# Last two attention layers: the two quads of heads share one 128-row tile, merged by GpSimd, before one output product

## The chip, the cores and the metric

The kernel runs on the 8 cores of one Trainium2 chip. Each core works on two of the 16 images and no core waits for another. The metric is the device time in microseconds of the slowest core. Engines are named as in the profile: PE (TensorE matmul), PEld (its weight load), DVE (VectorE), ACT (ScalarE), POOL (GpSimd), SP (SyncE, which here only issues transfers).

## The reference, cut to what matters

Four attention layers follow one another on images of 128 channels by 1024 positions. The last two have 8 heads of 16 channels; all four keep the full 1024 by 1024 scores of each head. Layer 2, cut:

```
Q, K, V = xt @ Wq + bq, xt @ Wk + bk, xt @ Wv + bv       # xt: 1024 positions x 128 channels
A = softmax(einsum('bhqd,bhkd->bhqk', Qh, Kh) / sqrt(16))
Y = einsum('bhqk,bhkd->bhqd', A, Vh)                      # back to 1024 x 128
out = xt + Y @ Wo + bo
```

Layer 3 is the same with a group norm in front (32 groups), and a projection `w_proj` with bias behind. Layers 0 and 1 (1 head of 128 channels, 4 heads of 32) are not touched by the change.

## The kernel before, in words

**Turns.** A core has two slots (images) and four layers, so eight turns: turn 0 is layer 0 of image 0, turn 1 layer 0 of image 1, and so on to turn 7, layer 3 of image 1. In each turn the attention of one image and layer runs on all engines, and beside it, cut into numbered steps, runs all that comes between the layers for the other image (`enter`): finishing the mix of its last layer, norm, projections, splitting of q and k, and the first 48 maximum tiles. Turns 4 and 5 are layer 2, turns 6 and 7 layer 3. The steps are dealt out evenly over the points of a turn by `Alongside`; the order of every engine's instructions is so fixed by hand, and semaphores only hold it together.

**A turn of layer 2 or 3.** 8 heads are two quads of four. A unit is a quad and a half (512) of the queries, so there are four units of 16 score tiles. For each tile PE writes scores (4 strips of 32 columns at once, `strips`), ACT takes the exponential into a ring (`probs`), and PE multiplies by the values (`mix23`) into `mix_ps`, which ACT copies to `y`. In the same stretch PE writes 128 maximum tiles for the next turn into the side banks of PSUM, of which there are three, and DVE reduces each of them over its 512 columns (line 1512). DVE takes its instructions in order, so whatever stands between two reductions holds up the side banks, and PE behind them.

**Where the sums are.** The values stand in `v_pad`, 32 columns a head: 16 of values, a one in column 16, and zeros. So strip h of a product holds the head's 16 channels in rows 32h to 32h+15, the sum of its exponentials in row 32h+16, and zeros. `y` has one block of 1024 columns for each quad.

**The finish of a mix** (`finish_mix`, three times: in turn 5 for layer 2 of image 0, in turn 6 for layer 2 of image 1, in turn 7 for layer 3 of image 0). SP moves the rows of sums of both quads to the tile `den`, 128 by 64. DVE inverts them and splits the inverse in three bf16 parts (`invert`, lines 1459 to 1467: five small instructions, each waiting for the one before). SP moves the parts to 12 rows for each quad (`inv_rows`). PE spreads them to 128 rows by a product with `pick_b` (`spread_inverse`), once for each quad and half, so four times; ACT copies each to `xn`, POOL multiplies `y` by it (line 1101). Then PE makes the output product (`out_project`): for each half of the columns one product for each quad, added up in a side bank, and DVE adds the residual (line 1481). The finish of layer 3 of image 1, at the very end, takes another way and is not touched.

Of the kernel before, what the change touches and what calls it, by code (L numbers as in the profile page):

```python
# [128 lines left out]
def idle(n):  # L129

    for _ in range(n):
        yield
# [60 lines left out]
FINISHED = ["inv0", "inv1", "inv2", "inv3", "out0", "out1"]  # L193
# [17 lines left out]
ACT_READS = {"q0", "q1", "k0", "k1", "fc2", "gate0", "gate1", "inv0", "inv1", "inv2", "inv3"}  # L211
# [57 lines left out]
def build(nc, x, p, out):  # L269

    with ExitStack() as ctx:
# [41 lines left out]
        inv_rows = [qp["h"][0:12, :], kp["h"][0:12, :]]  # L313
# [22 lines left out]
        for n, width in WEIGHTS.items():  # L336
# [10 lines left out]
        ident_b, pick_b = sb("ident_b", [128, 128], BF16), sb("pick_b", [12, 128], BF16)  # L347
# [33 lines left out]
            rows_landed=16, den_landed=16, inv_ready=1, inv_landed=16, pooled_ready=1, gain_ready=1, vec_did=1,  # L381
# [47 lines left out]
        def _(pe):  # L429
# [109 lines left out]
            def out_project(key, s, weights, scaled):  # L539
# [49 lines left out]
            def finish_mix(key, s, layer):  # L589
                yield from idle(1 + DENOM_STEPS)  # L590
                yield from spread_inverse(key, pick_b[:, :], 4)
                yield from out_project(key, s, [w_out[layer][:, g, :] for g in range(QUADS)], 4)
# [154 lines left out]

            def mix23(s, i):

                n, u, c = tile_0[0] + i, i // 16, i // 2 % CH  # L750
                pe.wait_ge(S["probs_ready"], t["probs_ready"].value(n + 1))
                bank_free(c)
                for h in range(4):
                    ins = pe.matmul(mix_ps[32 * h:32 * h + 32, :], v_pad[s][:, c, 4 * (u // 2) + h, :],  # L754
                                    probs[:, (n - 1 + h // 2) % RING, HALVES[h % 2]], start=c == 0, stop=c == CH - 1,
                                    tile_position=(0, 32 * h))
# [129 lines left out]
        def _(sp):  # L886
# [10 lines left out]

            sp.wait_ge(S["ones_ready"], 1)
# [62 lines left out]
            def denominators(s):  # L961
# [3 lines left out]
                moves = [(y[s][16:128:32, N * g:N * g + N], slice(64 * g, 64 * g + 64), inv_rows[g]) for g in range(QUADS)]  # L965
# [83 lines left out]
        def _(pool):  # L1049
# [45 lines left out]

            def scale_mix(key, s, count):

                for i in range(count):
                    yield
                    pool.wait_ge(S["beside_taken"], t["beside_taken"].value(USE[key, f"inv{i}"]))  # L1100
                    pool.tensor_tensor(y[s][:, bank(i)], y[s][:, bank(i)], xn[:, HALVES[i % 2]], ALU.mult).then_inc(S["scaled"], 1)  # L1101
# [72 lines left out]
        def _(act):  # L1174
# [54 lines left out]
            def spread_inverse(key, s, count):  # L1229


                for i in range(count):
                    act.wait_ge(S["beside_full"], full.value(USE[key, f"inv{i}"]))
                    if i >= 2:
                        act.wait_ge(S["scaled"], t["scaled"].value(t["scaled"].n + i - 1))
                    act.activation(xn[:, HALVES[i % 2]], beside_at[key, f"inv{i}"], ACT.Copy).then_inc(S["beside_taken"], 1)  # L1236
                    yield from idle(SCALE_STEPS)
                t["scaled"].n += count

            def finish_mix(key, s):  # L1240
                yield from idle(1 + DENOM_STEPS)
                yield from spread_inverse(key, s, 4)
                yield from idle(OUT_STEPS)
# [125 lines left out]
        def _(vec):  # L1369
# [10 lines left out]
            def setup():  # L1380
# [4 lines left out]
                vec.tensor_copy(pick_b[:, :], w["pick"][0:12, :])  # L1385
# [352 lines left out]
```

## Time and profile before

| | |
|---|---|
| median of 3 runs | 650.73 us (648.55, 650.73, 719.73) |
| the profiled execution | 647.6 us |
| span of its slowest core (core 4) | 645.8 us |
| spans of all cores | 642.0 to 645.8 us |
| PE busy | 587.1 us, 91% |
| DVE busy | 499.8 us, 77% |
| ACT busy | 424.7 us, 66% |
| POOL busy | 75.9 us, 12% |
| turns 5, 6, 7 by the last copies of a mix | about 344 to 446, 446 to 548, 548 to 636 us |

The busy share is an average over very different stages. What a change is worth in a turn is read from the instructions in order of time there: which engine has no gaps, and what ends the gaps of the others.

### The profile page before, as it was taken

How to read it: one execution, taken by the hardware profiler on the slowest of the kernel's cores; microseconds unless marked ns; L12 is line 12 of the kernel's file. 1: busy time of each engine (PE TensorE's matmuls, PEld its weight loads, DVE VectorE, ACT ScalarE, POOL GpSimd, SP SyncE). 2: the span in 40 equal slices, each digit the busy share in tenths (PEclk: the TensorE clock that was granted, in tenths of full speed). 3: DMA queues.
4: the chain of work that ended last, by engine and by line, in shares of the span. 5: the costliest groups of instructions: out<-in, count | busy, mean ns of one | idle time of the engine just before them, and what ended most of it. 6: DMA issues, size and time to landing. Idle time of an engine off the chain costs nothing.

```text
span 645.8 us, 15315 instructions; the slowest of 8 cores (642.0 to 645.8 us)
## 1 busy us (share of the span) xinstructions
PE 587.1 (91%) x6571; PEld 247.0 (38%) x6571; DVE 499.8 (77%) x915; ACT 424.7 (66%) x546; POOL 75.9 (12%) x82
## 2 busy tenths in 40 slices
PE   4879999997888778999999999999999999999996
PEld 3545455342332222543333334343334343333432
DVE  3472445877679996889999788999887999999571
ACT  2464365787785335697776668676668776777782
POOL 3000030022060000041000304000302300001100
PEclk9999999998987779999999999999999999999998
DMA  5000025015071000062000004400001700000000
GB/s 164 0 2 1 1 97 164 0 66 195 1 163 36 2 2 1 3 146 56 2 2 8 3 1 99 102 3 5 6 2 32 168 3 3 3 8 3 2 35 33
DMA packets 12552, 26.10 MB, mean 40 GB/s; under 512 B 2980, under 2 KB 3236, under 8 KB 12356
## 3 DMA queue, kind: packets, MB, share of 16 engines
q1 hardware_dynamic: 12196, 25.04, 14.4%
q8 instruction: 52, 0.85, 0.6%
q10 hardware_dynamic: 288, 0.08, 0.1%
q14 instruction: 16, 0.13, 0.1%
HBM read 2.65 MB, written 1.05 MB: 6 GB/s over the span
## 4 chain that ended last, share of the span: by engine, by line
PE 67%; DVE 16%; issue 7%; ACT 5%; POOL 3%; DMA 2%; ACTq 0%; DVEq 0%; POOLq 0%
PE side_ps L471 21%; PE mix_ps L754 14%; PE score_ps L471 14%; DVE row_max L1512 8%; PE side_ps L476 3%; PE mix_ps L722 3%; PE score_ps L683 2%; PE score_ps L679 2%; DVE probs L1648 2%; PE mix_ps L743 2%; ACT probs L1336 1%; ACT probs L1330 1%; PE side_ps L722 1%; PE side_ps L708 1%; DMA k_wide<-k_low 1%
## 5 line engine op out<-in xcount | busy, mean ns | idle before, releaser
L1512 DVE TENSOR_REDUCE row_max<-side_ps 128x1 f32<-128x512 f32 x489 | 306.5, 681 | 32.3 <-PE side_ps L471 29.5
L1336 ACT ACTIVATE probs<-score_ps 128x1024 f32<-128x1024 f32 x256 | 249.4, 1021 | 84.6 <-PE score_ps L471 84.4
L471 PE MATMUL side_ps<-k_wide,q_wide 96*32 96x512 bf16 x1956 | 193.8, 384 | 8.1 <-DVE row_max L1512 5.3
L471 PE MATMUL score_ps<-q_wide,k_wide 98*32 98x512 bf16 x2048 | 178.6, 379 | 3.0 <-ACT probs L1336 2.8
L754 PE MATMUL mix_ps<-probs,v_pad 128*32 128x512 f32 x1024 | 132.8, 592 | 0.8 <-ACT probs L1336 0.8
L1330 ACT ACTIVATE probs<-probs,row_shift 128x1024 f32<-128x1024 f32 x68 | 77.9, 1146 | 54.4 <-DVE probs L1648 54.1
L1648 DVE TENSOR_SCALAR_CACHE_REDUCE probs<-score_ps 128x1024 f32<-128x1024 f32 x68 | 82.4, 1217 | 25.3 <-PE score_ps L683 14.7
L471 PEld LDWEIGHTS side_ps<-k_wide,q_wide 96*32 96x32 bf16 x1956 | 53.2, 95 | 112.2 <-DVE row_max L1512 51.5
L471 PEld LDWEIGHTS score_ps<-q_wide,k_wide 98*32 98x32 bf16 x2048 | 57.7, 97 | 79.4 <-issue 34.1
L683 PE MATMUL score_ps<-k_wide,q_wide 128*128 128x512 f32 x128 | 55.9, 518 | 13.0 <-DVE probs L1648 10.4
L754 PEld LDWEIGHTS mix_ps<-probs,v_pad 128*32 128x32 f32 x1024 | 32.3, 110 | 23.6 <-ACT probs L1336 3.5
L683 PEld LDWEIGHTS score_ps<-k_wide,q_wide 128*128 128x128 f32 x128 | 22.5, 205 | 48.9 <-DVE probs L1648 27.0
L1101 POOL TENSOR_TENSOR y_all<-y_all,xn 128x512 f32<-128x512 f32 x12 | 15.3, 1276 | 211.8 <-ACT xn L1236 211.8
L679 PE MATMUL score_ps<-k,q 128*128 128x512 f32 x64 | 30.5, 598 | 0.1
L743 PE MATMUL mix_ps<-probs,v_scaled 128*32 128x512 f32 x104 | 21.8, 738 | 3.3 <-POOL v_scaled L1142 3.3
L1623 DVE RECIPROCAL row_inv<-row_sum 128x1 f32<-128x1 f32 x16 | 2.6, 163 | 28.4 <-ACT probs L1330 28.4
L471 PE MATMUL side_ps<-y_all,weights_sb 128*32 128x512 f32 x168 | 21.8, 617 | 1.9 <-ACT y_all L1304 1.1
L722 PE MATMUL mix_ps<-probs,v_full 128*128 128x512 f32 x48 | 21.7, 592 | 0.0
L708 PE MATMUL side_ps<-weights_sb,probs 128*128 128x128 f32 x128 | 17.9, 274 | 4.2 <-ACT probs L1313 3.0
L1142 POOL TENSOR_TENSOR v_scaled<-v_full,row_inv 128x128 f32<-128x128 f32 x16 | 6.4, 400 | 122.2 <-DVE row_inv L1630 122.2
L708 PEld LDWEIGHTS side_ps<-weights_sb,probs 128*128 128x128 f32 x128 | 15.0, 142 | 14.1 <-issue 12.8
L1330 ACT ACTIVATE y_all<-y_all,row_shift 128x1024 f32<-128x1024 f32 x12 | 13.8, 1147 | 8.5 <-DVE y_all L1648 8.3
(168 smaller groups left out, 502.6 us busy)
## 6 DMA issues: line engine op xcount, KB each, us to landing
q_wide<-q_high SPq DMA_DIRECT2D x20, 256.0 KB
k_wide<-k_high SPq DMA_DIRECT2D x20, 256.0 KB
q_wide<-q_high SPq DMA_DIRECT2D x4, 512.0 KB
k_wide<-k_high SPq DMA_DIRECT2D x4, 512.0 KB
q_wide<-q SPq DMA_DIRECT2D x4, 512.0 KB
k_wide<-k SPq DMA_DIRECT2D x4, 512.0 KB
weights_sb<-weights SPq DMA_DIRECT2D x1, 1168.0 KB, 11.5
x_in<-x SPq DMA_DIRECT2D x2, 512.0 KB, 7.5
```

Source lines behind the costliest of these rows:

```text
L471: ins = pe.matmul(tile[rows, :], left[:, rows], right, start=start, stop=stop, tile_position=(0, 32 * strip))
L476: return pe.matmul(tile[:, :], left, right, start=start, stop=stop)
L679: ins = pe.matmul(tile[:, HALVES[j]], q[s][:, chunk(i)], k[s][:, HALVES[j]], start=True, stop=True)
L683: ins = pe.matmul(tile[:, HALVES[j]], q_wide[s][0:L1_ROWS, h, chunk(c)], k_wide[s][0:L1_ROWS, h, HALVES[j]], start=True, stop=True)
L708: ins = pe.transpose(pair_ps[:, chunk(c)], probs[:, i, chunk(c)], w["ident"])
L722: ins = pe.matmul((held_mix[0] if held else mix_ps)[:, :], v_full[s][:, c, :], held_rows[:, :, chunk(c)] if held else probs[:, 4 * u:4 * u ...
L743: ins = pe.matmul([mix_ps, side[0]][j][cols, :], v_scaled[:, c % 2, cols], ring(first + h)[:, HALVES[j]], start=c == 0, stop=c == CH - 1, ...
L754: ins = pe.matmul(mix_ps[32 * h:32 * h + 32, :], v_pad[s][:, c, 4 * (u // 2) + h, :], probs[:, (n - 1 + h // 2) % RING, HALVES[h % 2]], st ...
L1330: act.activation(ring(n), ring(n), ACT.Exp, bias=row_shift[:, i % RING:i % RING + 1], scale=-1.0, accum_out=row_sum[:, i // 4 % 2, i % 4:i ...
L1336: act.activation(probs[:, n % RING, :], score_ps[n % 2][:, :], ACT.Exp, scale=SCALE[layer]).then_inc(S["probs_ready"], 1)
L1512: vec.tensor_reduce(row_max[s][:, i:i + 1], tile[:, :], AX.X, ALU.max).then_inc(S["max_taken"], 1)
L1648: vec.tensor_scalar(ring(n), score_ps[0 if lone(turn, i) else n % 2][:, :], -SCALE[0] if layer == 0 else -1.0, None, ALU.mult, ALU.min, ac ...
```

## The change

A strip of the second quad is taken 16 columns earlier from `v_pad`: it then begins with the one and the zeros of the head before, and has its own head's values in its last 16 columns. So in `y` the second quad has its sums in rows 32h and its channels in rows 32h+16 to 32h+31, where the first quad has sums and zeros. When the rows of sums have been moved out (`den_landed`), POOL multiplies each half of each quad by a column of ones and zeros that keeps its 16 rows (`of_quad`), and adds the second to the first (`merge_quads`): six instructions of 128 by 512. From there one tile holds all 8 heads: the inverses come from 24 rows by one product for each half, ACT copies and POOL scales twice, not four times, and the output product has one weight matrix (`w_both`). The last turn keeps the old strips. At the start SP loads `w_both` in 16 small transfers of 16 rows and DVE builds `pick_b` and `of_quad`; the second half of `pick_b` is a transfer more.

The core of the diff:

```
-                t["inv_landed"].n += 3 * (count // 2)
+                t["inv_landed"].n += 3 * QUADS
                 pe.wait_ge(S["inv_landed"], t["inv_landed"].so_far())
+                yield from idle(SCALE_STEPS * 2)
                 for i in range(count):
                     beside = use_beside(key, f"inv{i}")
-                    tiling(key)(beside, pick, inv_rows[i // 2][0:pick.shape[0], HALVES[i % 2]]).then_inc(S["beside_full"], 1)
+                    tiling(key)(beside, pick, inv_rows[:, HALVES[i]]).then_inc(S["beside_full"], 1)
...
-                    for g, weight in enumerate(weights):
-                        ins = tiling(key)(beside, weight, y[s][:, N * g + half.start:N * g + half.stop], g == 0,
-                                          g == len(weights) - 1)
-                    ins.then_inc(S["beside_full"], 1)
+                    tiling(key)(beside, weight, y[s][:, half]).then_inc(S["beside_full"], 1)
...
+            def value_strip(s, c, head, last):
+                first = 32 * head - (0 if last else DIM[2] * (head // 4))
+                return v_pad[s][:, c, :, :].rearrange("p h d -> p (h d)")[:, first:first + 32]
...
+            def merge_quads(s):
+                first, second = (y[s][:, N * g:N * g + N] for g in range(QUADS))
+                t["den_landed"].n += QUADS
+                pool.wait_ge(S["den_landed"], t["den_landed"].so_far())
+                for half in HALVES:
+                    for g, quad in enumerate((first, second)):
+                        pool.tensor_tensor(quad[:, half], quad[:, half], of_quad[:, g:g + 1].broadcast_to([128, HALF]), ALU.mult).then_inc(S["merged"], 1)
+                    t["merged"].n += 2
+                    yield from idle(3)
+                pool.wait_ge(S["merged"], t["merged"].so_far())
+                for half in HALVES:
+                    pool.tensor_tensor(first[:, half], first[:, half], second[:, half], ALU.add).then_inc(S["merged"], 1)
+                    yield from idle(2)
+                t["merged"].n += 2
...
             def finish_mix(key, s):
-                yield from idle(1 + DENOM_STEPS)
-                yield from scale_mix(key, s, 4)
+                yield from idle(6)
+                pool.wait_ge(S["pick_ready"], 2 + QUADS)
+                yield from merge_quads(s)
+                yield from idle(1 + DENOM_STEPS + SCALE_STEPS * 2 - 16)
+                yield from scale_mix(key, s, 2)
                 yield from idle(OUT_STEPS)
```

On POOL, at the finish in turn 6 (the square brackets name the semaphores that a row waits for), there stood four multiplications by the inverse, of which the first waits for ACT:

```order
L1101 TENSOR_TENSOR y_all<-y_all,xn 128x512 [waits beside_taken] x4
```

and now stand eight instructions, six of them ahead of the first inverse:

```order
L1123 TENSOR_TENSOR y_all<-y_all,of_quad 128x512 [waits den_landed,pick_ready]
L1123 TENSOR_TENSOR y_all<-y_all,of_quad 128x512 x3
L1128 TENSOR_TENSOR y_all<-y_all 128x512 [waits merged]
L1128 TENSOR_TENSOR y_all<-y_all 128x512
L1139 TENSOR_TENSOR y_all<-y_all,xn 128x512 [waits beside_taken,merged]
L1139 TENSOR_TENSOR y_all<-y_all,xn 128x512 [waits beside_taken]
```

The first four need only the sums to be moved out (`den_landed`), for which DVE's inversion waits too.

On PE in turn 5 the first two of the four spreads (`pick_b`) stood between scores, maximum tiles (`side_ps<-k_wide,q_wide`) and a mix like this:

```order
L471 MATMUL score_ps<-q_wide,k_wide 32x512 x8
L471 MATMUL side_ps<-q_high,pick_b 32x512 x4
L471 MATMUL side_ps<-k_wide,q_wide 32x512 x4
L471 MATMUL score_ps<-q_wide,k_wide 32x512 x4
L471 MATMUL side_ps<-k_wide,q_wide 32x512 x4
L754 MATMUL mix_ps<-probs,v_pad 32x512 x4
L471 MATMUL side_ps<-q_high,pick_b 32x512 x4
```

and now the same piece has none, the two that are left standing where the third and the fourth stood:

```order
L475 MATMUL score_ps<-q_wide,k_wide 32x512 x8
L475 MATMUL side_ps<-k_wide,q_wide 32x512 x4
L475 MATMUL score_ps<-q_wide,k_wide 32x512 x4
L475 MATMUL side_ps<-k_wide,q_wide 32x512 x4
L763 MATMUL mix_ps<-probs,v_pad 32x512 x4
```

A little later on PE, the output product of a half and what stands behind it was this

```order
L471 MATMUL side_ps<-y_all,weights_sb 32x512 x8
L471 MATMUL side_ps<-k_wide,q_wide 32x512 x4
L471 MATMUL score_ps<-q_wide,k_wide 32x512 x8
L471 MATMUL side_ps<-k_wide,q_wide 32x512 x4
L471 MATMUL score_ps<-q_wide,k_wide 32x512 x4
L471 MATMUL side_ps<-y_all,weights_sb 32x512 x8
```

and is now this, at the same point of the turn and with half the strips:

```order
L475 MATMUL side_ps<-y_all,w_both 32x512 x4
L475 MATMUL side_ps<-k_wide,q_wide 32x512 x4
L475 MATMUL score_ps<-q_wide,k_wide 32x512 x8
L475 MATMUL side_ps<-k_wide,q_wide 32x512 x4
L475 MATMUL score_ps<-q_wide,k_wide 32x512 x4
L475 MATMUL side_ps<-y_all,w_both 32x512 x4
```

DVE's instructions in the finish, the five of the inversion among them, are the same and in the same order.

## Rows read from the trace of the kernel before

**Rows 1.** The page: the span.

```profile
span 645.8 us, 15315 instructions; the slowest of 8 cores (642.0 to 645.8 us)
```

**Rows 2.** By stretch: length, busy PE, PEld, DVE, ACT, POOL; granted clock; DMA.

```profile
344.00:446.00 102.00, 98.28 (x1471) 38.17 (x1467) 90.69 (x164) 73.06 (x84) 14.75 (x13) 1.00 0.15 34
...
548.00:590.00 42.00, 40.76 (x616) 15.75 (x612) 40.81 (x75) 31.02 (x33) 0.00 (x0) 1.00 0.02 5
590.00:646.00 56.00, 49.09 (x616) 19.66 (x604) 29.01 (x35) 34.68 (x40) 5.12 (x4) 0.97 0.06 20
```

**Rows 3.** Chain of waits, turn 5: start us, us, what (fp32 strips count double).

```profile
355.71 0.65 PE side_ps L471 x8
...
358.54 0.22 PE side_ps L471 x4
...
364.95 1.94 PE side_ps L471 x20
```

**Rows 4.** PE in order of time, turn 5, just behind the inversion.

```profile
350.76 0.40 PE L471 MATMUL side_ps<-k_wide,q_wide 96*32 96x512 bf16 x4 [0.61 <-DVE row_max L1512]
```

**Rows 5.** DVE in order of time, turn 5: inversion, reductions beside POOL and after an output product.

```profile
348.58 0.54 DVE L1459 RECIPROCAL inv<-den 128x64 f32<-128x64 f32 x1
349.16 0.20 DVE L1461 CAST inv_parts<-inv 128x64 bf16<-128x64 f32 x1
...
349.88 0.23 DVE L1467 TENSOR_TENSOR inv_parts<-inv,inv_parts 128x64 bf16<-128x64 f32 x1
350.02 6.16 DVE L1512 TENSOR_REDUCE row_max<-side_ps 128x1 f32<-128x512 f32 x10
...
362.49 3.06 DVE L1512 TENSOR_REDUCE row_max<-side_ps 128x1 f32<-128x512 f32 x5
366.94 0.69 DVE L1512 TENSOR_REDUCE row_max<-side_ps 128x1 f32<-128x512 f32 x1 [1.39 <-PE side_ps L471]
```

**Rows 6.** POOL in order of time: a pair back to back, the last scaling of turn 5.

```profile
145.22 2.51 POOL L1089 TENSOR_TENSOR k<-k,k_high 128x512 f32<-128x512 f32 x2 [1.36 <-DVE k_high L1437]
...
362.19 1.28 POOL L1101 TENSOR_TENSOR y_all<-y_all,xn 128x512 f32<-128x512 f32 x1 [0.30 <-ACT xn L1236]
```

**Rows 7.** Transfers: issues of the sums, turns 5 and 7; the page's landing of another.

```profile
344.85 1.23 SPq L967 DMA_DIRECT2D den<-y_all  x2
...
564.05 1.21 SPq L967 DMA_DIRECT2D den<-y_all  x2
...
out_image<-xs SPq DMA_DIRECT2D x4, 256.0 KB, 2.3
```

**Rows 8.** One cast of DVE (line 1449) in three turns, POOL's work beside it.

```profile
290.44 0.69 DVE L1449 CAST k_high<-k 128x1024 bf16<-128x1024 f32 x1
...
401.20 1.69 DVE L1449 CAST k_high<-k 128x1024 bf16<-128x1024 f32 x1
...
401.14 1.19 POOL L1078 TENSOR_TENSOR q_low<-q,q_high 128x512 bf16<-128x512 f32 x1
...
185.75 0.87 DVE L1449 CAST k_high<-k 128x1024 bf16<-128x1024 f32 x1 [0.52 <-POOL k L1071]
...
186.03 1.61 POOL L1076 TENSOR_TENSOR q_low<-q,q_high 128x512 bf16<-128x512 f32 x1
```

**Rows 9.** DVE in order of time, turn 7: reductions without a gap, the inversion.

```profile
563.25 8.77 DVE L1512 TENSOR_REDUCE row_max<-side_ps 128x1 f32<-128x512 f32 x14
571.94 0.55 DVE L1459 RECIPROCAL inv<-den 128x64 f32<-128x64 f32 x1
```

**Rows 10.** PE near the end, and PE's clock in the window that follows.

```profile
634.30 1.06 PE L754 MATMUL mix_ps<-probs,v_pad 128*32 128x512 f32 x8 [0.75 <-ACT probs L1336]
636.09 1.37 PE L774 MATMUL side_ps<-weights_sb,y_all 128*128 128x4 f32 x8 [0.72 <-ACT y_all L1306]
...
636.00:640.00 4.00, 3.91 (x36) 2.52 (x40) 0.26 (x1) 0.03 (x1) 0.00 (x0) 0.58 0.00 0
```

**Rows 11.** DVE in order of time at the start, behind its casts of the setup.

```profile
22.39 0.29 DVE L1388 TENSOR_TENSOR worked_out<-columns_sb,side_ps 128x1 f32<-128x1 f32 x3 [6.68 <-PE side_ps L440]
```

More of the change, by code:

```diff
@@ L346, in build @@
         v0_turned, v0_out = sb("v0_turned", [C, C]), sb("v0_out", [C, C])
-        ident_b, pick_b = sb("ident_b", [128, 128], BF16), sb("pick_b", [12, 128], BF16)
+        ident_b, pick_b = sb("ident_b", [128, 128], BF16), sb("pick_b", [24, 128], BF16)
+        pick_all = sb("pick_all", [12, 128], BF16)
+        by_head = lambda tile: tile.rearrange("p (h d) -> p h d", h=4)
+        of_quad = sb("of_quad", [128, QUADS])
+        w_both = {layer: sb(f"w_both{layer}", [C, C]) for layer in (2, 3)}
         power = sb("power", [C, 1])
@@ L590, in finish_mix @@
                 yield from idle(1 + DENOM_STEPS)
-                yield from spread_inverse(key, pick_b[:, :], 4)
-                yield from out_project(key, s, [w_out[layer][:, g, :] for g in range(QUADS)], 4)
+                pe.wait_ge(S["both_in"], 16 * (2 * 4 * QUADS + 1))
+                yield from spread_inverse(key, pick_b[:, :], 2)
+                yield from out_project(key, s, w_both[layer][:, :], 2)
             def finish(s):
@@ L895, in _ @@
             sp.dma_start(weights[:, split:], p["weights"][:, split:]).then_inc(S["rest_in"], 16)
+            at = {n: sum(list(WEIGHTS.values())[:i]) for i, n in enumerate(WEIGHTS)}
+            for layer in (2, 3):
+                for h in range(4):
+                    for g in range(QUADS):
+                        start = at[f"out{layer}"] + C * g
+                        sp.dma_start(w_both[layer][32 * h + 16 * g:32 * h + 16 * g + 16, :],
+                                     p["weights"][32 * h:32 * h + 16, start:start + C]).then_inc(S["both_in"], 16)
+            sp.wait_ge(S["pick_ready"], 2)
+            sp.dma_start(by_head(pick_b[12:24, :])[:, :, 16:32], by_head(pick_all[:, :])[:, :, 16:32]).then_inc(S["both_in"], 16)
             sp.wait_ge(S["ones_ready"], 1)
@@ L964, in denominators @@
                 length, heads = den.shape[1], 4
-                moves = [(y[s][16:128:32, N * g:N * g + N], slice(64 * g, 64 * g + 64), inv_rows[g]) for g in range(QUADS)]
+                moves = [(y[s][16 - 16 * g:128:32, N * g:N * g + N], slice(64 * g, 64 * g + 64), inv_rows[12 * g:12 * g + 12, :])
+                         for g in range(QUADS)]
                 for row, at, _ in moves:
@@ L1233, in spread_inverse @@
                     act.wait_ge(S["beside_full"], full.value(USE[key, f"inv{i}"]))
-                    if i >= 2:
-                        act.wait_ge(S["scaled"], t["scaled"].value(t["scaled"].n + i - 1))
-                    act.activation(xn[:, HALVES[i % 2]], beside_at[key, f"inv{i}"], ACT.Copy).then_inc(S["beside_taken"], 1)
+                    act.activation(xn[:, HALVES[i]], beside_at[key, f"inv{i}"], ACT.Copy).then_inc(S["beside_taken"], 1)
                     yield from idle(SCALE_STEPS)
-                t["scaled"].n += count
             def finish_mix(key, s):
-                yield from idle(1 + DENOM_STEPS)
-                yield from spread_inverse(key, s, 4)
+                yield from idle(1 + DENOM_STEPS + SCALE_STEPS * 2)
+                yield from spread_inverse(key, s, 2)
                 yield from idle(OUT_STEPS)
@@ L1384, in setup @@
                 vec.tensor_copy(ident_b[:, :], w["ident"])
-                vec.tensor_copy(pick_b[:, :], w["pick"][0:12, :])
+                vec.memset(pick_b[:, :], 0.0).then_inc(S["vec_did"], 1)
+                vec.wait_ge(S["vec_did"], did.next())
+                vec.tensor_copy(by_head(pick_b[0:12, :])[:, :, 0:16], by_head(w["pick"][0:12, :])[:, :, 0:16]).then_inc(S["pick_ready"], 1)
+                vec.tensor_copy(pick_all[:, :], w["pick"][0:12, :]).then_inc(S["pick_ready"], 1)
+                for g in range(QUADS):
+                    vec.tensor_reduce(of_quad[:, g:g + 1], by_head(w["ident"])[:, :, 16 * g:16 * g + 16], AX.XY, ALU.max).then_inc(S["pick_ready"], 1)
                 vec.wait_ge(S["beside_full"], full.value(USE["setup", "bias"]))
```

16 lines of the change are left out of this document (9 added, 7 removed).

## The prediction

> **What bounds the kernel now.** The page comes first: the span is 645.8 us [rows 1], and PE is the busiest engine, which says little over stages so different. The second view is busy time by stretch. In turn 5, where the change first acts, PE works 98.28 of 102 us at the full clock (1.00, which is 2.4 GHz) and DVE 90.69; turn 6 reads the same within 0.2 us; in turn 7 up to 590 us PE and DVE are both full (40.76 and 40.81 of 42) [rows 2]. So PE is the bound in all three turns, with DVE close behind. The third view is the instructions in order of time around the finish of the mix. There the reader is to see two things: where DVE waits for PE (its first reduction behind an output product waits 1.39 us [rows 5]), so that PE's time removed there is time won; and where PE waits for DVE. The second happens at one place, just behind the inversion: PE stands 0.61 us because a side bank is not free [rows 4]. Whatever lengthens the inversion is paid by PE there, microsecond for microsecond, as DVE has no gap before 356 us [rows 5].
>
> The sum is made against the profiled execution's own time, 647.6 us (span 645.8 and 1.8 around it). The median of the three runs is 3.1 us above it, the fastest 0.95 above. I give the time on the scale of the profiled execution; 2% is 13 us, about what can be told from no change here.
>
> **What is removed on PE.** A spread and the maximum tile behind it take 0.65 us in the chain of waits, a maximum tile alone 0.22, so a spread is 0.43 [rows 3]. Two of four go: 0.86 us a finish. An output product of one half with the tile behind it is 1.94 us, so 1.72 without the tile [rows 3], and half of its strips go: 0.86 us for each half, 1.72 for both. Together 2.58 us a finish and 7.7 us for the three. In turns 5 and 6 DVE waits for PE behind both products, so this passes on. In turn 7 the products fall in the last stretch, where PE is still the one that works most (49.09 of 56 against 34.68 of ACT [rows 2]). I count all of it, at most 7.7 and, if the two early spreads only run into DVE, 6.0. ACT's two copies fewer and POOL's two multiplications fewer lie beside PE and are counted at nothing.
>
> **What is added on POOL.** Six instructions of 128 by 512 go ahead of the first scaling. A pair of that size back to back takes 2.51 us, so each is 1.25 [rows 6], and the merge 7.5. It begins when the sums have been moved. The second transfer of them is issued by 346.1 us [rows 7]; the page gives 2.3 us from issue to landing for another transfer. Counted from the second issue's start (345.5) that is 347.8, and the merge ends near 355.3, or near 356 if DVE is let in between. The first scaling that is left stands where the third stood, some 1.6 us ahead of the fourth at 362.19 [rows 6], and comes 0.86 earlier: near 359.7. So the merge itself is hidden, with over 3 us to spare: its length costs nothing. The distance from the last spread to the output product is not changed, and the last scaling ended at 363.5 [rows 6] ahead of a product at 364.95 [rows 3], so no new wait arises there.
>
> **What the merge does to DVE.** This is the term that decides. The transfer that releases POOL is the one that DVE's inversion waits for, so from now on the two run together, where POOL was idle. The trace shows what that does. The same cast of DVE takes 0.69 us alone, and 1.69 us when it begins 0.06 us behind a POOL instruction that runs 1.19 [rows 8]: it stood for about 1.0 us, until POOL was done. The other way round, at 186.03 a POOL instruction took 1.61 instead of about 1.19, because DVE's cast had begun first, itself late behind a short one of POOL [rows 8]. So they take turns, whole instructions at a time. Reductions from PSUM show no such lengthening: five in 3.06 us beside a scaling of POOL, ten in 6.16 without [rows 5, 6], 0.61 each both times. The merge costs them nothing.
>
> The inversion is a reciprocal and then cast, subtraction, cast, subtraction: 1.5 us in all, each behind the last [rows 5]. The casts are of the kind shown. No row shows a subtraction of two SBUF tiles beside POOL: it costs between 0.23 us, as now, and 0.23 plus the rest of a POOL instruction, about 1.0. I take the upper end, since the only DVE rows with SBUF operands that met POOL at work behaved so. The Trainium skill (SBUF — State Buffer, "Who interferes with whom") says that a VectorE cast in a two-port mode, or an instruction with two SBUF inputs, takes the port pair that GpSimd uses, and that the second to come blocks for the whole of the first. On the casts the trace agrees; for the subtractions no row here shows it. By the page all four instructions wait, which is the case summed below; if the rows' kind, the casts, were the only one, the sum would be the second rival's.
>
> Now the turns. POOL's second instruction runs to about 350.2; the first cast, due at 349.16, waits for it, ends, and POOL's third starts before the subtraction is issued; that waits 1.2, POOL's fourth is in front of the second cast, another 1.2; the last subtraction meets POOL's own wait between multiplications and additions, and slips through or loses 1.2 more. The chain grows by 1.0 + 1.2 + 1.2 = 3.4 us less what starts under way, say **3.3**, between 2.8 and 4.2. PE pays it in turn 5 and in turn 6: 6.6 us. In turn 7 the sums are issued by 565.3 [rows 7] but DVE comes to them at 571.94 [rows 9], when POOL is at its fifth instruction; one cast and one subtraction wait, 0.6 and 0.8: **1.4** us, which a DVE without a gap passes to PE. If only casts wait, the two turns cost about 2.0 each and the last 1.2.
>
> **PE's clock.** PE then stands for 0.61 + 3.3 = 3.9 us in one piece. Nothing of the sort happens in these turns now. Near the end, after waits of only 0.75 and 0.72 us close together, the granted clock is 0.58 over 4 us [rows 10], so some 3.4 us of them ran at 1.2 GHz, and 1.7 us of PE's work was lost. I expect one such fall in turn 5 and one in turn 6, 1.7 each: 3.4 us. Bounds: none, or twice that.
>
> **The start.** DVE has five small instructions more in the setup (each near 0.2 us, as its neighbours), and then waits for PE for 6.68 us [rows 11], so nothing is lost. The 17 transfers are behind all others on SP's queue, and SP's next work is in the second turn. Cost: nothing; if that cover were gone, about 1 us.
>
> **The sum.** -7.7 + 6.6 + 1.4 + 3.4 = +3.7: 647.6 becomes **651.3**, that is 651 us. This is no change by the bound above.
>
> **The rivals.**
> - *No contention on these small instructions* (they are 64 columns, the cast of rows 8 has 1024; perhaps they slip between). For it: nothing in the trace shows a short one blocked. Against it: the blocked time is that of the other's instruction. Then the gain stands whole, -7.7: 640 us. Chance 0.18.
> - *Only the casts wait.* -7.7 + 4.0 + 1.2 = -2.5: 645 us. Chance 0.15.
> - *All wait, but the clock holds.* +3.7 - 3.4 = +0.3: 648 us. Chance 0.17.
> - *Slower than before beyond the forecast*: the one mechanism is the clock. If the stall lowers it for twice as long in both turns (+3.4) and the last subtraction waits too (+0.9 each), 651.3 + 3.4 + 1.8 = 656.5. It decides once PE's stand is over 4 us. For it: in the trace a fall comes after far shorter waits. Against: PE is busy before and after. Chance 0.09.
> - *The merge comes late* and the scaling holds up the output product. It decides if POOL's six take over 2.4 us each; the row has 1.25. Every microsecond beyond costs three. Chance 0.02, 660 us or more.
> - That the products are not halved can't be: the order of the program shows it.
>
> **How the numbers follow.** The forecast itself has chance 0.39 (649 to 654). 640 to 656 leaves out the upper end of the clock rival, the last rival and the runs just under 640. Faster by over 2% would need 13 us, more than all that is removed: 0.01. Slower by over 2%: the last rival and the tail of the clock's, 0.04. Within 2%: 0.95.
>
> **What would show it.** Two output strips of 0.86 us a finish, two spreads, as said. Each step shows so: the casts and subtractions of the inversion last over 1 us instead of 0.20 and 0.23 in turns 5 and 6; the wait of PE for DVE's reduction behind it grows from 0.61 to about 3.9 us; the clock of a window behind that wait is under 1.00; POOL's first six instructions are at work from 347.8 relative to now. Wrong I am if the inversion still takes 1.5 us beside a working POOL (then it is 640), or if PE's wait grows less than the inversion (then DVE had slack that I did not see).

## The result, and the profile after

The changed kernel takes 655.47 us (median of 5 runs, 653.62 to 656.22), the kernel before beside it 649.47. The ratio is 1.0085, with a 95% interval of 1.0062 to 1.0108: some 5.5 us slower, and no change by the bound of 2%. One execution of the kernel before, 719.73 us, fell in the chip's slower state, as some do whatever the kernel, and the ratio leaves it out. 651 was forecast, between 640 and 656. The profiled execution took 655.47 us, against 647.6 before: that is inside the range, but above the 649 to 654 that the forecast itself stood for. The page's first line, engine totals and granted clock:

```profile
span 653.7 us, 15198 instructions; the slowest of 8 cores (646.1 to 653.7 us)
...
PE 585.6 (90%) x6499; PEld 245.0 (37%) x6499; DVE 507.5 (78%) x919; ACT 421.7 (65%) x540; POOL 87.8 (13%) x94
...
PEclk9999999998989779999998999999899999989998
```

The instruction count falls, as it should ([rows 1] has 15315), and the time does not. By stretch, same windows and columns as [rows 2]:

```profile
344.00:446.00 102.00, 95.22 (x1409) 37.53 (x1404) 91.84 (x161) 70.95 (x81) 18.67 (x17) 0.98 0.15 34
...
548.00:590.00 42.00, 39.90 (x580) 15.36 (x576) 38.93 (x68) 28.49 (x31) 6.55 (x6) 0.96 0.02 4
```

In turn 5 PE works 95.22 of 102 us, not 98.28, and its clock is 0.98, not 1.00. DVE is at work longer (91.84 against 90.69) with fewer instructions in the window (161 against 164): some of them take longer.

Which ones, the order of time tells. DVE in turn 5, the inversion (of before: [rows 5]):

```profile
348.87 0.54 DVE L1502 RECIPROCAL inv<-den 128x64 f32<-128x64 f32 x1
349.44 0.63 DVE L1504 CAST inv_parts<-inv 128x64 bf16<-128x64 f32 x1
350.11 0.99 DVE L1506 TENSOR_TENSOR inv<-inv,inv_parts 128x64 f32<-128x64 f32 x1
351.14 0.93 DVE L1508 CAST inv_parts<-inv 128x64 bf16<-128x64 f32 x1
352.10 1.33 DVE L1510 TENSOR_TENSOR inv_parts<-inv,inv_parts 128x64 bf16<-128x64 f32 x1
```

and POOL at the same time:

```profile
347.99 4.03 POOL L1123 TENSOR_TENSOR y_all<-y_all,of_quad 128x512 f32<-128x512 f32 x4 [54.24 <-DMA den<-y_all]
352.10 2.48 POOL L1128 TENSOR_TENSOR y_all<-y_all 128x512 f32<-128x512 f32 x2
364.82 1.26 POOL L1139 TENSOR_TENSOR y_all<-y_all,xn 128x512 f32<-128x512 f32 x1 [10.24 <-ACT xn L1275]
```

POOL's four multiplications end some 1.01 us apart, near 349.0, 350.0, 351.0 and 352.0; DVE's four small instructions end at 350.07, 351.10, 352.07 and 353.43. Each waits for the POOL instruction under way, and POOL's next one is in before DVE's next is issued. The reciprocal, beside a POOL at work all the while, still takes 0.54. (In 15 of the 16 inversions of turns 5 and 6 all four wait. In the other, turn 5 of core 0, the last subtraction began within 0.01 us of POOL's fifth instruction, did not wait and took 0.22; POOL's pair took 2.58 us there, not 2.48.) PE pays, at the place that [rows 4] showed:

```profile
354.10 0.40 PE L475 MATMUL side_ps<-k_wide,q_wide 96*32 96x512 bf16 x4 [3.66 <-DVE row_max L1555]
354.32 1.47 PE L763 MATMUL mix_ps<-probs,v_pad 128*32 128x512 f32 x8
355.57 0.65 PE L475 MATMUL side_ps<-k_wide,q_wide 96*32 96x512 bf16 x4
```

It stands 3.66 us instead of 0.61, so its wait has grown by 3.05, as has the inversion (from 1.52 to 4.57 on this core). And behind that a maximum tile takes 0.65 instead of 0.39: its clock has fallen to half. Two windows behind the stands of turns 5 and 6 (the last three figures of a row: clock, DMA share, GB/s):

```profile
354.00:358.00 4.00, 3.90 (x36) 1.39 (x40) 3.22 (x6) 0.46 (x1) 0.58 (x1) 0.60 0.07 12
...
459.00:463.00 4.00, 4.00 (x36) 1.30 (x32) 2.24 (x4) 0.80 (x1) 0.00 (x0) 0.50 0.07 10
```

In turn 7 DVE comes to the sums later: it starts the reciprocal beside POOL's fifth instruction, the first cast meets the sixth and waits it out, and then POOL is done, so the first cast alone waits (the same tile's instructions over the three turns: shortest, median, longest in ns; the shortest is turn 7's, but for the first cast, whose longest is):

```profile
L1504 DVE CAST inv_parts<-inv x3: 629/670/1064, 349.4 to 579.5; 128x64 bf16<-128x64 f32 x3
L1506 DVE TENSOR_TENSOR inv<-inv,inv_parts x3: 226/994/995, 350.1 to 580.6; 128x64 f32<-128x64 f32 x3
L1508 DVE CAST inv_parts<-inv x3: 195/931/932, 351.1 to 580.9; 128x64 bf16<-128x64 f32 x3
L1510 DVE TENSOR_TENSOR inv_parts<-inv,inv_parts x3: 225/1335/1336, 352.1 to 581.1; 128x64 bf16<-128x64 f32 x3
```

### The profile page after: what moved, and what is told of

It is laid out like the page before. It is cut to its first block, busy times and chain, and to the rows that moved or that the text cites. A ratio compares the mean times of both kernels' runs of the same rounds, so it can differ in the third digit from the quotient of the medians.

```text
span 653.7 us, 15198 instructions; the slowest of 8 cores (646.1 to 653.7 us)
## 1 busy us (share of the span) xinstructions
PE 585.6 (90%) x6499; PEld 245.0 (37%) x6499; DVE 507.5 (78%) x919; ACT 421.7 (65%) x540; POOL 87.8 (13%) x94
## 4 chain that ended last, share of the span: by engine, by line
PE 65%; DVE 18%; issue 7%; ACT 5%; POOL 2%; DMA 2%; ACTq 0%; DVEq 0%; POOLq 0%
PE side_ps L475 20%; PE mix_ps L763 14%; PE score_ps L475 14%; DVE row_max L1555 8%; PE side_ps L480 3%; PE mix_ps L725 3%; PE score_ps L682 2%; PE score_ps L686 2%; DVE probs L1691 2%; ACT probs L1374 1%; PE mix_ps L746 1%; DMA weights_sb<-weights 1%; ACT probs L1368 1%; PE side_ps L725 1%; PE side_ps L711 1%
## 5 line engine op out<-in xcount | busy, mean ns | idle before, releaser
L475 PE MATMUL side_ps<-k_wide,q_wide 96*32 96x512 bf16 x1956 | 196.6, 391 | 15.0 <-DVE row_max L1555 12.1
L475 PE MATMUL score_ps<-q_wide,k_wide 98*32 98x512 bf16 x2048 | 180.8, 384 | 3.0 <-ACT probs L1374 2.7
L763 PE MATMUL mix_ps<-probs,v_pad 128*32 128x512 f32 x1024 | 135.1, 601 | 0.8 <-ACT probs L1374 0.8
L1123 POOL TENSOR_TENSOR y_all<-y_all,of_quad 128x512 f32<-128x512 f32 x12 | 12.1, 1039 | 158.4 <-DMA den<-y_all 158.4
L746 PE MATMUL side_ps<-probs,v_scaled 128*32 128x512 f32 x104 | 18.1, 627 | 0.0
```

The source lines that it names most:

```text
L475: ins = pe.matmul(tile[rows, :], left[:, rows], right, start=start, stop=stop, tile_position=(0, 32 * strip))
L746: ins = pe.matmul([mix_ps, side[0]][j][cols, :], v_scaled[:, c % 2, cols], ring(first + h)[:, HALVES[j]], start=c == 0, stop=c == CH - 1, ...
L763: ins = pe.matmul(mix_ps[32 * h:32 * h + 32, :], value_strip(s, c, 4 * (u // 2) + h, n >= SLOTS * sum(STEPS) - STEPS[3]), probs[:, (n - 1 ...
```

## A measure by turns

The cores differ by 4 to 5 us in when they come to turn 5, and in the clock of the last stretch, so the span of the slowest core is a blunt measure. A finer one: on every core, the distance from one issue of the sums (den<-y_all) to the next, and from the last to the end of the core's span. Each holds one finish. Here are the medians over the eight cores, for the profiled execution of each kernel, in us; "inversion" is the time from the reciprocal's start to the last subtraction's end, and "half clock" the time at 1.2 GHz in that turn, core 0 to core 7. The kernels are those of the next section.

| kernel | turn 5 | turn 6 | turn 7 to end | inversion, turns 5, 6 / 7 | half clock in turn 5 | half clock in turn 6 |
|---|---|---|---|---|---|---|
| before | 101.59 | 117.69 | 80.11 | 1.52 / 1.52 | none | none, one core 3.4 |
| the setup alone | 101.57 | 117.71 | 81.51 | 1.52 / 1.52 | none | two 3.4 |
| after | 103.91 | 121.44 | 79.18 | 4.50 / 2.33 | five cores 3.4, three 6.8 | two 3.4, six 6.8 |
| merge left out | 99.26 | 116.02 | 78.38 | 1.52 / 1.52 | none | none, one 3.4 |
| merge behind the inversion | 99.59 | 116.34 | 78.38 | 1.52 / 1.52 | none | none, one 3.4 |
| merge in quarters | 100.34 | 117.88 | 81.21 | 2.59 / 2.71 | two 3.4 | four 3.4 |
| merge in wholes | 105.78 | 122.53 | 78.73 | 5.52 / 1.89 | seven 6.8, one 3.4 | all 6.8 |
| POOL only writes | 99.89 | 116.56 | 78.47 | 2.09 / 1.52 | one 3.4 | none |
| before plus POOL's work | 105.90 | 121.94 | 80.36 | 4.16 / 1.72 | six 3.4, one 6.8 | seven 3.4 |

The setup alone does the same work as before in these turns, so its row shows what two executions of like code differ by: 0.02 us in the first two columns, but 1.4 in the last, where five of its cores had 3.4 to 10.8 us at half clock. The last column is a rough one.

After less before is +2.32, +3.75 and -0.93: +5.1 us, beside the 5.5 of the ratio. The spans of the slowest cores differ by 7.9. Most of what is over comes from the last stretch, where core 1, the slowest of after, had 8.7 us at half clock and five other cores 2.2 or less.

## The experiments

**Theory:** the small DVE instructions of the inversion wait for whole POOL instructions of the merge; PE stands for it, and its clock falls after the stand. **Rival A:** the loss lies elsewhere (in the longer setup, in the masked spread, in POOL's later scalings). **Rival B:** only the clock matters, the contention itself is hidden.

**The setup alone.** The kernel before, with the setup's additions (17 transfers, five small DVE instructions) and a wait of PE for them; nothing else.

```diff
+            for layer in (2, 3):
+                for h in range(4):
+                    for g in range(QUADS):
...
+                        sp.dma_start(w_both[layer][32 * h + 16 * g:32 * h + 16 * g + 16, :],
...
             def finish_mix(key, s, layer):
                 yield from idle(1 + DENOM_STEPS)
+                pe.wait_ge(S["both_in"], 16 * (2 * 4 * QUADS + 1))
```

> The kernel before, with the change's preparations at the start alone: the 17 transfers and DVE's five small instructions, whose results nobody uses. Theory: DVE's instructions lie in its wait of 6.7 us and the transfers behind all others, so ratio 1.000 within 0.002. Rival (part of the measured loss is made at the start, where the large load of weights lands 0.6 us later): 1 to 2 us more, ratio 1.002 to 1.003.

Measured: 651.05 us, ratio 1.0002 (0.9992 to 1.0013), as expected. The setup costs nothing that shows.

**The merge left out.** The changed kernel, but POOL's six instructions are not issued: the two quads are not put together, so the finish uses one quad alone.

```diff
-                for half in HALVES:
-                    for g, quad in enumerate((first, second)):
-                        pool.tensor_tensor(quad[:, half], quad[:, half], of_quad[:, g:g + 1].broadcast_to([128, HALF]), ALU.mult).then_inc(S["merged"], 1)
...
-                    pool.tensor_tensor(first[:, half], first[:, half], second[:, half], ALU.add).then_inc(S["merged"], 1)
```

> The changed kernel without POOL's six instructions of the merge; so the second quad is left out of the last two layers' output products and the sums are in them. It is the saving on PE alone. Theory: 642 us, ratio 0.988, the same as with the merge put behind the inversion, which shows that the merge's own 6.5 us are hidden. Rival (the merge's length holds up the scaling and with it the output product): this one is faster than the one with the late merge by a microsecond or more. Rival (DVE is the real bound, so taking time from PE gives nothing): ratio 1.00.

Measured: 642.71 us, ratio 0.9881 (0.9865 to 0.9897). By turns against before: -2.33, -1.67, -1.73, in all -5.7. The longer setup, the masked spread and the later scalings are all still there, and the kernel is faster than before, so rival A falls: the whole loss goes with the merge. But not all of the 2.58 us a finish that was forecast comes out, and the three turns do not save alike. The start of DVE's reductions, counted from the issue of the sums, merge left out less before, core 0:

| us behind the issue | 12.5 | 15.7 | 19.4 | 25.0 | 99 |
|---|---|---|---|---|---|
| turn 5 | 0.00 | -0.76 | -0.60 | -2.32 | -2.38 |
| turn 6 | 0.00 | -0.76 | -0.60 | -1.66 | -1.66 |

The two spreads bring 0.76 and keep 0.60. The products (between 19.4 and 25 us) bring 1.72 in turn 5, which is the forecast's figure, and 1.06 in turn 6. There PE, now early, meets a wait that it did not have. PE's rows of turn 6, merge left out, core 0, the two halves of the product:

```profile
461.59 1.03 PE L475 MATMUL side_ps<-y_all,w_both 128*32 128x512 f32 x8
...
464.29 1.07 PE L475 MATMUL side_ps<-y_all,w_both 128*32 128x512 f32 x8 [0.59 <-DVE xs L1513]
```

and the second half of before, which waited for nothing (core 4):

```profile
469.26 1.92 PE L471 MATMUL side_ps<-y_all,weights_sb 128*32 128x512 f32 x16
```

DVE's rows of the moment, merge left out:

```profile
462.89 0.69 DVE L1544 TENSOR_REDUCE row_max<-side_ps 128x1 f32<-128x512 f32 x1 [0.52 <-PE side_ps L475]
463.50 0.74 DVE L1513 SCALAR_TENSOR_TENSOR xs<-side_ps,worked_out,xs 128x512 f32<-128x512 f32 x1
```

The second half waits 0.59 us until DVE has taken the first out of its bank (line 1513, until 464.24). In turn 7 a like wait of 0.89 us, for DVE's work behind a reciprocal of 512 columns, costs 0.86 of the 2.58, where PE did not wait before (merge left out, same core):

```profile
608.82 1.07 PE L475 MATMUL side_ps<-y_all,weights_sb 128*32 128x512 f32 x8 [0.89 <-DVE xs L1513]
```

**The merge behind the inversion.** The changed kernel with one wait more on POOL: the merge begins when the inversion's last piece is there.

```diff
                 pool.wait_ge(S["den_landed"], t["den_landed"].so_far())
+                pool.wait_ge(S["inv_ready"], t["inv_ready"].next())
```

> The changed kernel, but POOL's merge waits for DVE's inversion to be done, not only for the transfer of the sums. Theory (the inversion's instructions and the merge's shut each other out, PE stands for it, and PE's clock falls after that): the inversion is back at 1.5 us in all three finishes, PE's wait behind it at 0.6 us, the clock stays at 1.00 in turns 5 to 7, and all of the 7.7 us taken from PE shows: about 642 us where the kernel before has 649.5, ratio 0.988. Some 0.3 us may be lost in turns 5 and 6, where the merge's last instruction now meets the two small instructions behind the row maxima. Rival (the time went to the start, to the smaller products being slower, or to the old and new strips): it stays at about 655, ratio 1.008, since none of these is touched.

Measured: 644.30 us, ratio **0.9902** (0.9884 to 0.9921): faster than before by about 6.4 us, where 0.988 was expected. The work is the changed kernel's whole; only its moment is another. DVE in turn 5, core 5:

```profile
352.71 0.20 DVE L1505 CAST inv_parts<-inv 128x64 bf16<-128x64 f32 x1
352.94 0.22 DVE L1507 TENSOR_TENSOR inv<-inv,inv_parts 128x64 f32<-128x64 f32 x1
353.20 0.20 DVE L1509 CAST inv_parts<-inv 128x64 bf16<-128x64 f32 x1
353.43 0.22 DVE L1511 TENSOR_TENSOR inv_parts<-inv,inv_parts 128x64 bf16<-128x64 f32 x1
353.57 6.16 DVE L1556 TENSOR_REDUCE row_max<-side_ps 128x1 f32<-128x512 f32 x10
...
359.99 0.50 DVE L1568 CAST neg_parts<-neg_max 128x16 bf16<-128x16 f32 x1
```

POOL and PE there:

```profile
353.82 4.03 POOL L1124 TENSOR_TENSOR y_all<-y_all,of_quad 128x512 f32<-128x512 f32 x4 [56.84 <-DVE inv_parts L1511]
357.93 2.52 POOL L1129 TENSOR_TENSOR y_all<-y_all 128x512 f32<-128x512 f32 x2
363.68 1.27 POOL L1140 TENSOR_TENSOR y_all<-y_all,xn 128x512 f32<-128x512 f32 x1 [3.22 <-ACT xn L1276]
```

```profile
354.31 0.40 PE L475 MATMUL side_ps<-k_wide,q_wide 96*32 96x512 bf16 x4 [0.61 <-DVE row_max L1556]
```

The inversion is back at 1.5 us, PE's wait at 0.61 and the clock at 1.00. The merge now lies beside ten reductions out of PSUM, which take the 6.16 us of [rows 5], and ends 3.2 us before the scaling needs it. It meets one small cast, 0.50 instead of 0.17. So the merge costs 0.3 us in turn 5 and in turn 6 (99.59 against 99.26) where it used to cost 4.65 and 5.42, the fall of the clock included: the place decides, not the amount of work.

A rival had been named for the pair of runs: if the merge's length holds up the scaling, the kernel without it is faster by a microsecond or more. By the ratios it is, by 1.4 us, though their intervals overlap. The rows do not bear the rival out: the scaling waited for ACT, 3.22 us behind the merge's end, and the turns differ by 0.33, 0.32 and 0.00 us, which is the cast. The 0.7 us that is left of the 1.4 is not explained.

**The merge in quarters.** Twelve instructions of 128 by 256 instead of six of 128 by 512, released as in the change.

```diff
+                size = N // 4
+                pieces = [slice(size * i, size * i + size) for i in range(4)]
+                for piece in pieces:
                     for g, quad in enumerate((first, second)):
...
-                    pool.tensor_tensor(first[:, half], first[:, half], second[:, half], ALU.add).then_inc(S["merged"], 1)
+                    pool.tensor_tensor(first[:, piece], first[:, piece], second[:, piece], ALU.add).then_inc(S["merged"], 1)
```

> The changed kernel with the same merge in 12 instructions of 128 by 256, not six of 128 by 512, released as early as in the change. Theory (each small instruction of the inversion waits for the rest of one POOL instruction): the wait scales with the length of POOL's instruction, now near 0.55 us. The inversion takes about 3.2 us, not 4.4, PE stands 2.3 us behind it, not 3.6. By the turns' saving of 5.8 us this gives -5.8 + 2 x 1.7 + 0.5 = -1.9 without a fall of the clock, ratio 0.997; with one fall in each of two turns +1.5, ratio 1.002. Rival (an inversion beside POOL is slowed by the share of the time POOL is busy, whatever its pieces): 4.4 us and ratio 1.0085 as in the change.

Measured: 649.72 us, ratio 0.9990 (0.9978 to 1.0001). DVE in turn 5, core 0:

```profile
350.86 0.20 DVE L1506 CAST inv_parts<-inv 128x64 bf16<-128x64 f32 x1
351.09 0.57 DVE L1508 TENSOR_TENSOR inv<-inv,inv_parts 128x64 f32<-128x64 f32 x1
351.69 0.51 DVE L1510 CAST inv_parts<-inv 128x64 bf16<-128x64 f32 x1
352.23 0.57 DVE L1512 TENSOR_TENSOR inv_parts<-inv,inv_parts 128x64 bf16<-128x64 f32 x1
```

A POOL instruction about half as long (0.58 us for 1.01) makes a blocked one about half as long. The inversion took 2.6 us, under the 3.2 expected, and the rival's 4.4 is excluded. On this core PE waited 1.61 us, and its clock held; on the cores where it fell for 3.4 us, turn 5 was 102.07 instead of 100.28 and turn 6 118.72 instead of 117.04. This gives both prices apart. Against the merge left out, the contention alone costs 100.28 - 99.26 = 1.02 us, just what the inversion grew on these cores (1.0), so rival B falls. And one fall of the clock costs 1.7, with inversions alike (core 7 against core 1 in turn 5, both 2.66: 102.05 and 100.38). Turns 5 and 6 are -1.3 and +0.2 against before, but turn 7 to the end is 1.1 longer: its inversion takes 2.71, and seven of the eight cores had 4.5 to 14.0 us at half clock there. So nothing is left of the gain.

**The merge in wholes.** Three instructions of 128 by 1024: the same edit, one piece instead of four.

> The changed kernel with the same merge in three instructions of 128 by 1024. Theory: POOL's instruction takes 2.0 to 2.5 us, so in turns 5 and 6 the first cast, the first subtraction and the second cast wait 0.7, 2.0 and 2.4: the inversion takes 6 to 6.5 us, PE stands over 5 us, the clock falls for 3.4 to 6.8 us; in turn 7 POOL is nearly done when DVE comes, so 1.5 us. In all -5.8 + 2 x 4.8 + 3.4 to 6.8 = +7 to +11: ratio 1.011 to 1.017. Rival (share of the time): as in the change, 1.0085.

Measured: 655.83 us, ratio 1.0074 (1.0051 to 1.0096), under the range expected. DVE in turn 5, core 2:

```profile
351.29 0.34 DVE L1506 CAST inv_parts<-inv 128x64 bf16<-128x64 f32 x1
351.66 1.85 DVE L1508 TENSOR_TENSOR inv<-inv,inv_parts 128x64 f32<-128x64 f32 x1
353.54 2.35 DVE L1510 CAST inv_parts<-inv 128x64 bf16<-128x64 f32 x1
355.93 0.23 DVE L1512 TENSOR_TENSOR inv_parts<-inv,inv_parts 128x64 bf16<-128x64 f32 x1
```

Two of them stand for a whole POOL instruction each (1.88 and 2.34), the last finds POOL done. The inversion is 5.5, not 6 to 6.5, and PE stands 4.5 to 4.7 us, not over 5. Turns 5 and 6 are 1.9 and 1.1 us longer than after, as the mechanism asks; turn 7 is 0.4 shorter, as POOL's last instruction was over sooner after DVE's arrival. By turns that is 7.6 us over before, within the 7 to 11 expected; by the ratio it is 4.8, which by itself would not tell the wholes from the change, the rival's 1.0085. It is the rows and turns 5 and 6 that exclude the rival. The three sizes give an inversion of 2.6, 4.5 and 5.5 us.

**POOL only writes.** The kernel with the merge left out, and in its place six fills of 128 by 1024 bf16 by POOL (two tiles not in use then), about 0.95 us each: as long as a multiplication, but they read nothing.

```diff
+                for tile in (qp["l"], kp["l"], qp["l"], kp["l"], qp["l"], kp["l"]):
...
+                    pool.memset(tile[:, :], 0.0).then_inc(S["merged"], 1)
```

> The kernel without the merge (second quad left out, sums in), and in the merge's place six POOL instructions that read nothing: they fill a tile of 128 by 1024 bf16 that is free, about 0.95 us each. A look at the inversion's five instructions. Theory, in the wording of the Trainium skill (SBUF — State Buffer, Who interferes with whom): casts wait for any POOL instruction, a subtraction of two SBUF tiles only for one that reads SBUF. A sentence by itself, for what rows show so far: casts of 0.20 us took 0.63 and 0.93, subtractions of 0.23 took 0.99 and 1.33 beside reading POOL instructions. So here: casts 0.5 to 0.9 us, subtractions 0.23 each, inversion about 2.5 us. Rival (any POOL instruction stops any DVE instruction on SBUF operands): subtractions 0.7 to 0.9 too, inversion about 4 us. Second rival (fills do not meet DVE at all): 1.5 us.

One run: 644.70 us. DVE in turn 5, core 4, POOL at work from 349.30 to 354.8:

```profile
350.94 0.25 DVE L1498 CAST inv_parts<-inv 128x64 bf16<-128x64 f32 x1
351.23 0.23 DVE L1500 TENSOR_TENSOR inv<-inv,inv_parts 128x64 f32<-128x64 f32 x1
351.49 0.64 DVE L1502 CAST inv_parts<-inv 128x64 bf16<-128x64 f32 x1
352.16 0.23 DVE L1504 TENSOR_TENSOR inv_parts<-inv,inv_parts 128x64 bf16<-128x64 f32 x1
```

The second cast waits for POOL to end its fill (351.08 and 0.99: until 352.07). The two subtractions, with POOL in the midst of a fill each time, take their 0.23. The inversion is 2.0 to 2.2 us, not the 2.5 expected, as the first cast had only 0.03 to 0.22 us left to wait; both rivals (4 us, 1.5 us) are excluded. So casts and subtractions wait for different things: a subtraction of two SBUF tiles for a POOL instruction that reads SBUF, a cast for one that only writes too. The Trainium skill (SBUF — State Buffer, "Who interferes with whom") says so of an instruction with two SBUF inputs: it contends with a GpSimd instruction that reads SBUF, not with one that only writes it. The rows agree: 0.99 to 1.33 us beside the merge, 0.23 beside the fills.

**The kernel before, with POOL's work added.** Six instructions of 128 by 512 in place (times one, plus zero), released by the same transfer. Nothing is taken off PE.

```diff
+                pool.wait_ge(S["den_landed"], t["den_landed"].so_far())
+                for i in (0, 2, 1, 3):
+                    pool.tensor_tensor(y[s][:, bank(i)], y[s][:, bank(i)], kept[:, 0:1].broadcast_to([128, HALF]), ALU.mult).then_inc(S["merged"], 1)
...
+                for i in range(2):
+                    pool.tensor_tensor(y[s][:, bank(i)], y[s][:, bank(i)], kept[:, 1:2].broadcast_to([128, HALF]), ALU.add).then_inc(S["merged"], 1)
```

> The kernel before, with six POOL instructions of the merge's size at the merge's place: four multiplications of y by a column of ones and two additions of a column of zeros, released by the transfer of the sums; all else as before. Theory: in turns 5 and 6 the inversion takes 4.4 us, not 1.5, PE stands 3.6 us behind it and its clock falls for 3.4 or 6.8 us; in turn 7 the inversion takes 2.3 us. In all 2 times (3.0 + 1.7 to 3.4) + 0.8 = 10 to 13 us more: 660 to 663, ratio 1.016 to 1.020. Rival (without contention of the two engines): 649.5, ratio 1.00. Rival (contention without the clock): +6.8, ratio 1.010.

Measured: 656.88 us, ratio 1.0101 (1.0084 to 1.0118), less than the 1.016 to 1.020 expected. DVE and PE in turn 5, core 7:

```profile
349.85 0.99 DVE L1478 TENSOR_TENSOR inv<-inv,inv_parts 128x64 f32<-128x64 f32 x1
350.88 0.93 DVE L1480 CAST inv_parts<-inv 128x64 bf16<-128x64 f32 x1
351.85 1.11 DVE L1482 TENSOR_TENSOR inv_parts<-inv,inv_parts 128x64 bf16<-128x64 f32 x1
```

```profile
353.61 0.62 PE L472 MATMUL side_ps<-k_wide,q_wide 96*32 96x512 bf16 x4 [3.34 <-DVE row_max L1527]
```

The mechanism stands alone here: the inversion grows to 4.16 us, PE waits 3.34 us on this core, turns 5 and 6 are 4.3 us longer each, 2.6 of it inversion and 1.7 one fall of 3.4 us. The ratio is that of the rival in which the clock holds (1.010), but the clock did not hold: it fell behind 14 of the 16 stands. The other two give the price of contention alone. Core 6 in turn 5 is 1.7 us longer than before, with an inversion 1.7 longer, and core 3 in turn 6 1.9, with an inversion 1.9 longer. By turns the loss is 8.8 us. Mis-sized was the amount: I had taken over the 6.8 us at half clock of after, where most cores had 3.4 here, and a larger loss in turn 7, which was 0.25.

## Why the prediction was right, and where it was off

The direction, the mechanism of the loss and the range held; the size of the gain and the length of the clock's fall did not, and the value was some 2 us too low on the scale of the ratio (5.5 us slower instead of 3.7) and 4.2 too low against the profiled execution. In the sum the misses partly cancel: a gain too large by 2.0 stands against an inversion too long by 1.2 in all, which is luck. The terms, over the three turns:

| term | forecast | measured | from |
|---|---|---|---|
| removed on PE | -7.7 (bound -6.0) | -5.7 | merge left out less before |
| inversion beside POOL, turns 5 and 6 | +6.6 | +6.0 | inversion 4.50 less 1.52, twice |
| the same in turn 7 | +1.4 | +0.8 | 79.18 less 78.38 |
| PE's clock, turns 5 and 6 | +3.4 | +4.1 | what is left: 1.67 and 2.44 |
| start | 0 | 0 | the setup alone |
| length of the merge | 0 | 0 | the first scaling waits for ACT, 10.24 us behind the merge |
| sum | +3.7 | +5.1 | after less before, by turns (the terms, rounded, give 5.2) |

- **Removed on PE**: the step that failed, by 2.0 us, and below the bound of 6.0 too. "I count all of it" holds for turn 5 but for 0.25 us (-2.33 of 2.58). In turns 6 and 7 PE's second or a later half of the product runs into a bank that DVE has not emptied, for 0.59 and 0.89 us. The lower bound, too, was put at the wrong place: the spreads do run partly into DVE (0.76 becomes 0.60), and the larger share is lost behind the products. [Rows 5] showed DVE waiting for PE before its first reduction there; that it has 0.74 us of its own to do before the bank comes free, it did not.
- **Inversion beside the merge**: right in kind for all four instructions, and the choice of the upper end for the subtractions too. The length differs because a multiplication by a broadcast column takes 1.01 us (4.03 for four), not the 1.25 that I took from a pair with two full inputs [rows 6]; the last subtraction, which might "slip through", did so once in 16, and else stood behind the first addition and took 1.33. The sign given, over 1 us each, was a little high: 0.63, 0.99, 0.93, 1.33. "PE pays it" held: PE's wait in turns 5 and 6 was 3.5 to 3.7 us in 15 of 16 stands, for the 3.9 forecast.
- **Turn 7**: DVE came at POOL's fifth instruction, as forecast, but the reciprocal covered the rest of it. The cast met the sixth, and the subtraction, forecast to wait too, found POOL done. Only the cast's wait, 0.86 us on core 1, was paid.
- **The clock**: one fall of 3.4 us was priced at 1.7 and costs 1.5 to 1.7 (after less merge left out less the inversion's growth, core by core; 1.7 in the quarters). But three cores in turn 5 and six in turn 6 had 6.8 us: the rival with twice the length, given 0.09, came true for 9 of the 16 stands, and with it the last subtraction's wait. Its condition was wrong: it asked for a stand of over 4 us, and these were 3.5 to 3.7. So was its price of 3.4 a turn: 6.8 us at half clock cost 2.5 to 3.1, since part of them passed while PE still stood. The length of the stand does not tell the two apart: core 1 stood for 3.66 us in turn 5 and had 3.4, core 5 for 3.67 and had 6.8. The moment of the fall does, in all 52 falls behind a stand in turns 5 and 6 of after, the quarters, the wholes and before plus POOL's work. The 25 of 6.8 us all began 0.54 us or more before PE worked again, and the 27 of 3.4 us at most 0.44 before, or later. What sets the moment is open.
- **The rivals**: no contention (640) and casts only (645) are excluded by the rows, and a clock that holds (648) by the windows at 0.60 and 0.50.

One difference of 2 us needs a word: leaving out the merge brings 5.7 us by turns and 7.7 by the ratio. The ratio compares slowest cores. The mean span over all eight cores and all the runs that the ratio compares is 645.7 us before and 638.9 without the merge, 6.8 apart; the other 0.9 is scatter between cores, the slowest being 3.1 above the mean before and 1.9 without. The mean granted clock of the same runs is 0.9708 before and 0.9730 without. With two levels only, that is an estimated 3.2 us less at half clock, worth up to 1.6 us, which can cover the 1.1 between 6.8 and 5.7. So the 5.7 is what the work taken off PE gives, and the rest of the 7.7 I put down to the clock near the end and to scatter; no run was made to show it. By the same mean over all cores, before plus POOL's work is 7.1 us slower than before and the wholes 6.1, between their ratios (6.6 and 4.8) and their turns (8.8 and 7.6).

## What to carry to other kernels

Work given to POOL "behind a transfer" starts at the very moment at which DVE's dependent work starts too: look at what DVE does with SBUF operands in those microseconds, and not only at whether POOL is idle. Here each of four dependent small DVE instructions met another POOL instruction, so the chain cost up to four of them. Let POOL wait for the chain's end and it runs beside PSUM reductions for 0.3 us (one line; 0.9902 against 1.0085 here). Where that order is not possible, shorter POOL instructions are a remedy (2.6 us of inversion against 4.5, ratio 0.9990 against 1.0085).

## What the runs showed of the hardware

- A cast or a subtraction of DVE on 64 columns, 0.20 or 0.23 us alone, waits out the POOL instruction under way, at each length tried, when POOL reads SBUF: issued just behind POOL's start, it took 0.5 to 0.7 us beside 256 columns, 0.9 to 1.3 beside 512, 1.8 to 2.4 beside 1024. Beside POOL fills of 0.95 to 0.99 us, which only write, a cast waited too (0.64) and a subtraction did not (0.23). A reciprocal of one SBUF input (0.54) and reductions out of PSUM (0.61 each) do not.
- POOL takes 1.01 us for 128 by 512 f32 times a broadcast column, and 1.25 with two full inputs; the same column product on 1024 takes 1.88, on 256 0.58.
- How often the granted clock went to half behind PE's stand (eight cores, turns 5 and 6, so 16 stands a kernel): never behind 0.6 us (before) or 1.1 to 1.3 (POOL only writes), though each of these kernels has one fall some 25 us later; 6 of 16 behind 1.6 to 1.8 (quarters), 14 of 16 behind 2.3 to 3.4 (before plus POOL's work), all 16 behind 2.4 to 3.7 (after), and all 16 behind 4.5 to 4.7 (wholes), 15 of these for 6.8 us.
